# Applying two layer norms on ScalarE instead of VectorE in an attention and expert layer

## What was changed

VectorE no longer makes (x - mean) * rstd. It makes shift = -mean * rstd for the four row tiles in one small instruction, and ScalarE makes rstd * x + shift, one activation for each tile of 128x256. In the first layer norm these stand at the end of ScalarE's step, behind the last copy of oT; in the second they stand behind the exponentials 7 and 8 of group 1. GpSimd's rstd and VectorE's shift wait for the applications of the sequence before.

```diff
@@ GpSimd, rsqrt
                 pool.wait_ge(eps_in[n], b + 1)
+                if not (isinstance(b, int) and b == 0):
+                    pool.wait_ge(xh_s[n], QT * b)
                 pool.tensor_tensor(rstd[n][:, :], veps[n][:, :], minus_half[:, :], ALU.pow).then_inc(rstd_s[n], 1)
@@ ScalarE
+            def ln_apply(n, b, half):
+                if half == 0:
+                    act.wait_ge(shift_s[n], b + 1)
+                    if not (isinstance(b, int) and b == 0):
+                        act.wait_ge(xt_full[n], KD * b)
+                        if n == 1:
+                            act.wait_ge(xn2_out, 16 * b)
+                for i in (2 * half, 2 * half + 1):
+                    act.activation(xh[n][:, i, :], xres[:, bass.ds(QT * b + i, 1), :].rearrange("p a d -> p (a d)"),
+                                   ACT.Identity, bias=shift[n][:, i:i + 1], scale=rstd[n][:, i:i + 1])\
+                       .then_inc(xh_s[n], 1)
...
             def prologue():
+                ln_apply(0, 0, 0)
+                ln_apply(0, 0, 1)
                 act.wait_ge(prep, PREP)
...
                 evac_v(0, 0)
+                ln_apply(0, 1, 0)
+                ln_apply(0, 1, 1)
                 evac_mT(0)
...
+                        if d and (g, k) in ((1, 7), (1, 8)):
+                            ln_apply(1, s - 1, k - 7)
...
                 evac_oT(s, GROUPS - 1)
+                if ln:
+                    ln_apply(0, s + 2, 0)
+                    ln_apply(0, s + 2, 1)
...
                 for k in range(KD):
                     evac_oTT(B - 1, k)
+                ln_apply(1, B - 1, 0)
+                ln_apply(1, B - 1, 1)
@@ VectorE
-            def ln_apply(n, b, half):
-                if half == 0:
-                    dve.wait_ge(rstd_s[n], b + 1)
-                    if not (isinstance(b, int) and b == 0):
-                        dve.wait_ge(xt_full[n], KD * b)
-                        if n == 1:
-                            dve.wait_ge(xn2_out, 16 * b)
-                for i in (2 * half, 2 * half + 1):
-                    dve.tensor_scalar(xh[n][:, i, :], tile_of(b, i),
-                                      mv[n][:, i, 0:1], rstd[n][:, i:i + 1], ALU.subtract, ALU.mult)\
-                       .then_inc(xh_s[n], 1)
+            def ln_shift(n, b):
+                dve.wait_ge(rstd_s[n], b + 1)
+                if not (isinstance(b, int) and b == 0):
+                    dve.wait_ge(xh_s[n], QT * b)
+                dve.scalar_tensor_tensor(out=shift[n][:, :], in0=mv[n][:, :, 0], scalar=-1.0, in1=rstd[n][:, :],
+                                         op0=ALU.mult, op1=ALU.mult).then_inc(shift_s[n], 1)
...
-                        if d and (g, k) in ((1, 6), (1, 7)):
-                            ln_apply(1, s - 1, k - 6)
+                        if d and (g, k) == (1, 6):
+                            ln_shift(1, s - 1)
...
                 if ln:
-                    ln_apply(0, s + 2, 0)
-                    ln_apply(0, s + 2, 1)
+                    ln_shift(0, s + 2)
```

More of the change, by code:

```diff
@@ L191, in layer @@
         rstd = [sb(f"rstd{i}", [P, QT]) for i in range(2)]
+        shift = [sb(f"shift{i}", [P, QT]) for i in range(2)]
         xh = [sb(f"xh{i}", [P, QT, D]) for i in range(2)]
@@ L259, in layer @@
         rstd_s = [sem("rstd_ln1"), sem("rstd_ln2")]
+        shift_s = [sem("shift_ln1"), sem("shift_ln2")]
         xh_s = [sem("xh_ln1"), sem("xh_ln2")]
@@ L663, in evac_mT, with step @@
                 act.activation(mT[:, :], M[0][0:2 * H, :], ACT.Copy).then_inc(mt_sb, 1)
-            def step(s, par, a, d, _):
+            def step(s, par, a, d, ln):
                 if a:
@@ L982, in prologue @@
                 ln_stats(0, 0, 0, 1)
-                ln_apply(0, 0, 0)
-                ln_apply(0, 0, 1)
+                ln_shift(0, 0)
                 dve.wait_ge(setup_in, 16 * NSETUP)
@@ L1002, in prologue @@
                 heads_second(0)
-                ln_apply(0, 1, 0)
-                ln_apply(0, 1, 1)
+                ln_shift(0, 1)
                 for n in range(S_BANKS):
@@ L1061, in last @@
                 ln_stats(1, b, b % 2, 1)
-                ln_apply(1, b, 0)
-                ln_apply(1, b, 1)
+                ln_shift(1, b)
                 route_first(b)
```

## What the kernel has to compute

```python
def _layernorm(x, axis=-1, eps=1e-05):
    m = jnp.mean(x, axis=axis, keepdims=True)
    v = jnp.var(x, axis=axis, keepdims=True)
    return (x - m) / jnp.sqrt(v + eps)

x = x + attention(_layernorm(x))     # Wq, Wk, Wv, rotary, causal softmax, Wo
x = x + experts(_layernorm(x))       # top 2 of 8, gelu, weighted sum
```

## Where the time went without the edit

| | us |
|---|---|
| median of 3 (1203.38 to 1204.63) | 1203.82 |
| profiled execution, its own time | 1201.34 |
| profiled execution, its span | 1199.6 |
| TensorE matmul busy | 1033.9 (86%) |
| VectorE busy | 770.4 (64%) |
| ScalarE busy | 497.9 (42%) |
| GpSimd busy | 368.7 (31%) |

### Profiler output for the unedited kernel

One profiled execution on the slowest core, in us unless ns is written; L12 is line 12 of the kernel. 1 busy time (PEld: TensorE's weight loads), 2 busy tenths in 40 slices (PEclk: granted clock), 3 DMA queues, 4 the chain that ended last, 5 costly groups with the idle time before them and its releaser, 6 DMA issues.

```text
span 1199.6 us, 24365 instructions
## 1 busy us (share of the span) xinstructions
PE 1033.9 (86%) x6849; PEld 801.3 (67%) x6903; DVE 770.4 (64%) x1688; ACT 497.9 (42%) x955; POOL 368.7 (31%) x381
## 2 busy tenths in 40 slices
PE   3779899797898979989883299999999999999996
PEld 1546565564655646566543189898989898898995
DVE  5966766776767777787325275757575757556553
ACT  1034444344343444434450055454445444544542
POOL 3000102103012040210222544545454545454542
PEclk9779999998999999989896599999999999999998
DMA  7241020210202112020001232333232323322211
GB/s 232 53 136 25 22 71 3 53 36 16 77 4 53 36 24 69 4 62 28 21 19 35 86 98 42 73 68 102 39 102 39 101 37 72 74 35 33 42 31 15
DMA packets 51415, 65.02 MB, mean 54 GB/s; under 512 B 10592, under 2 KB 40098, under 8 KB 51092
## 3 DMA queue, kind: packets, MB, share of 16 engines
q1 hardware_dynamic: 35364, 46.30, 12.8%
q0 software_dynamic: 15984, 17.86, 9.2%
HBM read 33.91 MB, written 18.02 MB: 43 GB/s over the span
## 4 chain that ended last, share of the span: by engine, by line
PE 63%; DVE 17%; issue 8%; DMA 4%; ACT 4%; SPq 2%; DVEq 1%; POOL 1%; ACTq 0%; POOLq 0%
PE S L1488 13%; PE PV L1510 7%; PE S L1510 7%; PE S L1289 6%; PE PV L1340 6%; PE T L1306 5%; PE T L1229 4%; DVE nmax L842 3%; PE T L1319 3%; PE M L1229 3%; PE M L1364 2%; PE M L1260 2%; PE S L1291 2%; DMA out<-yrow,slot_now 2%; PE M L1372 1%
## 5 line engine op out<-in xcount | busy, mean ns | idle before, releaser
L632 ACT ACTIVATE prob<-T 128x512 f32<-128x512 f32 x320 | 189.1, 598 | 262.0 <-PE T L1306 260.2
L842 DVE TENSOR_REDUCE nmax<-S 128x1 f32<-128x384 f32 (+3 forms) x352 | 208.7, 635 | 72.1 <-PE S L1291 70.9
L1488 PE MATMUL S<-W,xgT 128*128 x852 | 217.5, 404 | 9.5 <-DVE xgT L1165 8.5
L1289 PE MATMUL S<-KS,Q 128*128 128x384 f32 (+3 forms) x512 | 165.9, 387 | 38.5 <-DMA Q<-qlo 18.7
L1306 PE MATMUL T<-Q,K 128*128 128x384 f32 (+3 forms) x512 | 188.0, 437 | 10.1 <-DMA Q<-mT 10.1
L725 ACT ACTIVATE hTs<-hT 128x512 fp32r<-128x512 f32 x142 | 88.7, 624 | 251.4 <-DVE hT L1193 251.4
L1488 PEld LDWEIGHTS S<-W,xgT 128*128 128x128 f32 x852 | 156.9, 190 | 44.7 <-issue 13.7
L574 POOL DMA_INDIRECT out<-yrow,slot_now x71 | 114.8, 1617 | 168.7 <-DVE yrow L1182 158.1
L1193 DVE TENSOR_TENSOR hT<-T,biasT 128x512 f32<-128x512 f32 x142 | 91.3, 684 | 115.8 <-PE T L1229 115.8
L492 POOL TENSOR_TENSOR rstd<-veps,minus_half 128x4 f32<-128x4 f32 x16 | 16.4, 1027 | 422.6 <-DVE veps L757 422.6
L1289 PEld LDWEIGHTS S<-KS,Q 128*128 128x128 f32 x512 | 105.4, 209 | 49.5 <-issue 27.1
(11 more groups left out here) (156 smaller groups left out, 1380.1 us busy)
## 6 DMA issues: line engine op xcount, KB each, us to landing
raw<-in_L_ffn_W SPq DMA_DIRECT2D x16, 1024.0 KB, 4.9
Q<-qhi SPq DMA_DIRECT2D x128, 64.0 KB, 2.0
xres<-in_L_attn_x SPq DMA_DIRECT2D x8, 512.0 KB, 4.6
Q<-qlo SPq DMA_DIRECT2D x64, 64.0 KB, 2.0
out<-xres SPq DMA_DIRECT2D x8, 512.0 KB, 2.9
xn_rows<-xh SPq DMA_DIRECT2D x8, 512.0 KB, 2.9
xg<-xn_rows,tok_now POOLq DMA_INDIRECT x71
out<-yrow,slot_now POOLq DMA_INDIRECT x71
```

Source lines behind the costliest of these rows:

```text
L632: act.activation(prob[:, k, :], TT[k % 2][:, :], ACT.Exp).then_inc(exps, 1)
L842: dve.tensor_reduce(nmax[:, qt, h:h + nh], S[n % 3][:, 0:nh * w].rearrange("p (h w) -> p h w", h=nh), AX.X, ALU.max, negate=True).then_inc ...
L1289: pe.matmul(S[n % 3][:, w * i:w * i + w], QQ[par][:, h // 2, P * qt:P * qt + P], KS[h % 2][:, 0:w], start=True, stop=True)
L1488: last = pe.matmul(S[c][:, :], xgT[par][rows][:, P * k:P * k + P], Wf[:, bass.ds(2 * WE * half + WE * part + F * k + 512 * c, 512)], start ...
```

## Timing with the edit

Slower: a run takes 1.2% more time than it did.

The kernel after takes 1216.57 us, the median of four runs (1212.94 to 1222.34), against 1203.6 before: 1.0118 times as long, with a 95% interval of 1.0087 to 1.015. The profiled execution is the shortest of the four, 1212.94 us, with a span of 1211.2 us, so its trace shows a difference of 11.6 us of the 13.

The account below looks back on a forecast made before the run. TensorE was taken to set the pace in the attention stage; 1203.8 + 11.5 (wait) + 1.5 (second layer norm) - 1.2 (prologue) + 0.4 (end) + 2 (clock) = 1218 us, 8 times in 10 between 1210 and 1233.

Parts of the forecast that it names:

- The wait: At five step boundaries TensorE's transposes start some 2.3 us later, behind ScalarE's oT copy and four activations: 11.5 us in all.
- The back edge of the loop: At the sixth boundary, the loop's back edge, TensorE stands for 2.43 us anyway, which hides the added wait.
- The clock: Behind a boundary pause TensorE's projections may run slower (3.78 us against 1.98); 2 us taken, about one boundary of five.
- The second layer norm: Inside the step ScalarE gains four activations between exponentials, VectorE gives back 1.38 us between row maxima: +1.5 us in all.
- The prologue: Before the steps, about 1.2 us of VectorE's work is saved (1.38 less a small shift).
- The end: At the kernel's end, the extra hand-over between engines loses 0.4 us.
- The way to the other side: VectorE's 14 lighter applies free about 1 us each, later DMA waits absorb the boundary's wait: 1192 us; chance of faster 0.07.

## Review

### Why the prediction was right, and where its sizes were off

The prediction said 1218 us, slower, because ScalarE would normalise the next sequence's rows only behind its last copy of oT (the attention output), and TensorE's transposes, the first work of the next step, would wait. The time was 1216.57 us against 1203.6, and that is the main cause. With all 64 activations still on ScalarE, but the steps' four tiles, and the small shift that they need, ahead of that copy, the kernel took 1202.92 us (1.0002 of before, 0.9989 to 1.0015). With only the second layer norm on ScalarE it took 1202.81 us (1.0008). With only the steps' first layer norm there it took 1222.33 us (1.0149). So the place costs the 13 us, not the engine's load. A cost of the load of a few us is not excluded: in the trace of the kernel with the four tiles moved ahead, the steps are 5.2 us longer than before in sum, which an earlier start (step 0 ends 6.3 us earlier) hides.

The number came out of terms of other sizes. In the traces the six boundaries lost 16.4 us (from the last copy of oT in a step to the first in the next), the start gave back 5.2, and 0.4 is left over: 11.6 us between the two profiled executions, 13 between the medians.

**The wait: five boundaries of 2.3 us, 11.5 us in all.** TensorE stood 2.68 to 2.76 us at all six boundaries, 13.6 us at the five that were counted. The tile was mis-sized: it was taken as 380 ns from a copy out of PSUM, and a scaled and shifted tile takes 588 ns, four of them 2.06 us, one every 0.49 us. But not all of this pause delays the step. Before, TensorE waited 2.01, 1.91 and 1.42 us at three boundaries, a few us later, for the DMA that brings the row maxima; in the new kernel it does not, so 5.3 us of the pause took the place of waits that were there already. With ten matmuls that nobody reads put into the pause, so that the clock stayed up at five of six boundaries, the way from the last copy of oT to the next step's first exponential was 8.8 us longer than before, summed over the six. That is what the wait costs by itself. The Trainium skill, page "ScalarE: Activation LUTs", section "Rules for kernel authors", budgets about 0.3 us for each activation and 0.83 ns for each element; an estimate from that page for 256 elements is 0.51 us. This trace agrees with it for the pace, not for the length of one.

**The back edge of the loop hides its wait.** Only in part. TensorE's pause there is 2.75 us against 2.43, and behind the transposes it waits 2.09 us for ScalarE's copy of xT (the transposed rows) against 0.69. The stretch up to the first copy of oT in that step grew by 1.3 us, against 1.9 to 4.5 at the other five.

**The clock: 2 us, about one boundary of five.** This term was far too small. The clock fell at all six: the first four projections took 3.39 to 3.78 us, against 1.98 before at the five boundaries other than the back edge. The granted clock just behind one boundary was 0.66 of full, a mean of the two levels (1.2 and 2.4 GHz), and with the ten matmuls in the wait it was 1.00. Up to the next step's first exponential the new kernel needs 19.9 us more than before, summed over six boundaries, and with the ten matmuls 8.8: so the clock costs 11.1 us there. Yet with these the kernel took 1215.18 us, the time of the change. The loss is real but was covered: at full clock VectorE comes to the rotary part while GpSimd adds the output bias, one operation takes up to 3.1 us instead of 0.7, and behind the first exponentials the six stretches are together 10.4 us longer than without the matmuls. With GpSimd's addition moved into the second of the step's four groups, the kernel took 1226.14 us without the ten matmuls and 1209.54 with them; the stretch behind each boundary differs by 2.9 us (46.0 and 43.1 us on the mean of six). So a slow clock cost about 2.9 us at a boundary, and in the measured kernel a part of it was bought back by a collision that the delay avoids. That collision is in the kernel before also, at four of six boundaries (2.84 to 3.11 us), which the prediction did not see; behind the first exponentials the new kernel is 3.5 us shorter than before.

The Trainium skill, page "GPSIMD Engine Reference", section "1. Specifications", says that GpSimd's SBUF interfaces are shared with VectorE, with contention where a VectorE instruction has two SBUF inputs or runs in a 2-port mode. These traces agree: rotary products (two SBUF inputs) went from 0.69 to 3.06 us beside the addition and the tiny shift from 0.15 to 1.26, while four row maxima, read from PSUM, took 2.48 us with the addition beside their end and without it.

**The second layer norm: +1.5 us.** Alone it measured 0.9 us more, with an interval that holds zero. The prediction's sign is not borne out, nor refuted.

**The prologue: -1.2 us.** Step 0 ended 5.2 us earlier in the one trace. In the three profiled kernels with this work on VectorE it ended at 130.0 to 133.3 us, in the five with it on ScalarE at 125.3 to 131.0; the means differ by 3.8 us. From the first projection to the first row maximum the time fell from 19.7 to 18.1 us, about the size that was predicted; more came where the second sequence's first projections happened to run at 1.98 us and not 3.78, which two of those five did. One trace does not give this term.

**The end: +0.4 us.** The wait before the last transposes went from 5.40 to 6.28 us, 0.9.

**The way to the other side** was that VectorE's freed time would win 12 us while the boundary's wait was made up behind later DMA waits. Its second half came in part, the 5.3 us above. Its first half did not: the kernel with the second layer norm alone moved, which frees VectorE in the middle of seven steps, gained nothing.

So the sum came out well partly by luck. The wait by itself cost less than predicted (8.8 us for the 11.5) and the clock far more (11.1 for the 2); against them stood 3.5 us that the boundary gave back, with the collision avoided, and a prologue gain that was too small in the sum.

What stays open: the four runs of the changed kernel spread over 9.4 us, those with the ten matmuls over 2.4. The clock's fall may differ from run to run: the mean granted clock of the four, from the fastest to the slowest, was 0.947, 0.947, 0.942 and 0.939, while with the ten matmuls it was 0.948 to 0.950. That goes with the times, but only one execution of each has a trace, so where the clock fell in the others is not shown.

### What to carry to other kernels

When work moves to another engine, look first at the instruction in front of it in that engine's program. Here the four tiles could have begun at 200.58 us, when their shift was ready, and began at 203.21, behind a copy that waited for the bottleneck's last product. Moving four activations ahead of that copy was worth 13 us, and the choice of engine nothing that could be measured. A pause of the bottleneck should be priced with the slow clock behind it (11.1 us here, more than the 8.8 of the wait itself). Then look down the chain: a wait that stood there already may swallow part of the pause (5.3 us here), and what the next engine meets may give time back.

### What had not been expected of the hardware

One 128x1024 addition on GpSimd (2.36 us) held a VectorE operation beside it for nearly all of the addition's length: 0.69 us became 3.06, and a shift on 128x4 elements, 0.15 us, became 1.26. Ten matmuls that nobody reads, put into a wait of about 2.7 us, left TensorE's granted clock at 1.00 in the five microseconds around its end, where it was 0.66 in the changed kernel; the projections behind ran at 1.98 us at five of six boundaries. An activation from SBUF to SBUF with a scale and a shift per row took 588 ns for 128x256, 208 ns more than a plain copy of that shape from PSUM (380 ns).
